# Graph attention layer: x kept on the chip between the key/value and the query projection

## The chip, the core and the metric

The kernel runs on one core of one Trainium2 chip. The metric is the time of one execution on the device in microseconds; three runs of the kernel before gave 2624.13, 2625.4 and 2628.64 us, median 2625.4 us. The engines are named as in the profile: PE is TensorE (PEld its weight loads), DVE VectorE, ACT ScalarE, POOL GpSimd, SP SyncE, which here only starts DMAs. Each engine works through its own program; they meet at semaphores, and at a barrier where one block of the program ends and the next begins.

## The reference

A graph of 6,250 nodes with 256 features and 100,000 edges (src, dst), the edges sorted by dst. Layer 0 is an attention over the edges with 8 heads, a residual, a layer norm and a feed-forward part; layer 1 takes the mean of the rows of the neighbours. Cut to what matters here:

```python
q = (feat @ Wq).reshape(N, H, D)
k = (feat_c @ Wk).reshape(N, H, D)
v = (feat_c @ Wv).reshape(N, H, D)
e = einsum('ehd,ehd->eh', k[edge_src], q[edge_dst]) / sqrt(H * D)
m = segment_max(e, edge_dst); p = exp(e - m[edge_dst])
z = segment_sum(p, edge_dst); a = p / z[edge_dst]
ft2 = segment_sum(v[edge_src] * a[:, :, None], edge_dst)
rst = _layernorm(ft2.reshape(feat.shape) + feat, ln_g, ln_b)
...                       # feed-forward part, then
x = _layernorm(x + rst)
agg = segment_sum(x[src], dst) / max(counts, 1)
x = _layernorm(x + relu(agg @ W.T + b))
```

All three projections are products of the same x with parts of one weight matrix. The kernel gets x a second time transposed (`xT`, 256 x 6,400 with padding), since TensorE wants the contracted dimension on the partitions.

## The kernel before

The nodes are cut into 50 windows (blocks) of 128, in the code `WINS_PAD`. Four stages follow each other, each a block of the program with a barrier behind it.

**Front** (`front`, 0 to 112 us). `project(lo, hi)` computes keys and values of block w on PE: two products of 128x128 by 128x512 in fp32 (each shows as two matmul records), into one of two PSUM banks; `copy` on ACT moves them into the SBUF tile `kv_sb`, and SP stores them in chunks of `QB` = 5 blocks to the table `kv_rows` in HBM. x comes in chunks as well, 640 KB each, two of them in SBUF: SP's `chunk(c)` is `store(c)` and behind it `load(c + 2)`, so that load c + 2 starts once chunk c is projected and copied. Each load waits for nothing else but the queue. Beside it, in the gaps of PE, the tables that steer the edge stage are made from the edge list. `kv_sb`, the two chunks of x (`xt`), the k and v weights and the scratch tiles of the sort lie in `nodes`, a tile of 51 x 384 fp32 a partition that is free in this stage. At the end SP waits for the tables and for the last stores of kv rows, and then comes to the barrier:

```python
sp.wait_ge(tables_out, 112)
sp.wait_ge(kv_stored[0], 16 * CHUNKS // 2)
sp.wait_ge(kv_stored[1], 16 * CHUNKS // 2 + 16)
```

**Edge attention** (`edge_attention`, to about 1,215 us). It begins with the queries. SP loads the q weights and x again, chunk by chunk, into `kv` rows of the ring that are not yet used (`q_w`, `q_xt`). For each block PE makes two products of 128x128 by 128x256 in fp32 into one of four PSUM banks; ACT rounds the result to bf16 (`q_highs`), DVE subtracts (`q_lefts`), ACT rounds the rest (`q_mids`) and DVE subtracts again (`q_lows`): three bf16 planes of a block lie in 384 words of `nodes`, from word (w + 1) * 384. Seven times, behind blocks 5, 11, 17, ..., 41, ACT makes a one-hot matrix of a group for the edge laps in between (`measure_hot`, `mark_hot`). When all planes are there, PE clears the banks and the laps begin: 52 laps of 4 groups of 4 edge tiles. POOL gathers the kv rows of each tile with one indirect DMA, 16 in a lap, 832 in all, into a ring of `KV_RING` = 10 groups; a group's place is free again when PE has summed it. Before the first lap POOL can gather ahead, but the last two places of the ring, `LATE_PLACE` = 8 and 9, hold x, the q weights and `q_left` until the last block is done:

```python
if isinstance(n, int) and LATE_PLACE <= n < KV_RING:
    pool.wait_ge(q_lows, WINS_PAD)
```

So it gathers 8 groups (32 DMAs), waits for `q_lows`, gathers two groups more, and then waits until group 0 is summed.

**Feed-forward** (`node_ffn`, to about 1,614 us) and **mean of the neighbours** (`edge_mean`, to the end, 784 gathers on POOL) follow; the change doesn't touch them.

Of the kernel before, what the change touches and what calls it, by code (L numbers as in the profile page):

```python
# [12 lines left out]
P = 128  # L13
# [5 lines left out]
FC = F // P  # L19
# [35 lines left out]
LATE_PLACE = 8  # L55
# [53 lines left out]
def build(nc, x, xT, edges, wqkv, ln_g, ln_b, w1, b1, alpha, w2, b2, wT, bl, out):  # L109
    with ExitStack() as top:  # L110
# [22 lines left out]
        e.turns = e.sem("turns")  # L133
        with ExitStack() as life:
# [44 lines left out]
LAST_STORE = QB - 2  # L179


def front(nc, e):

    assert WINS_PAD % QB == 0 and CHUNKS % 2 == 0 and Q_SCALE == 2.0 ** -4
    with ExitStack() as ctx:
        ed = e.ed
        room = [0]

        def carve(rows, cols, dt):

            at, room[0] = room[0], room[0] + cols
            return e.nodes[:].bitcast(dt)[0:rows, at:at + cols]

        xt = carve(P, 2 * FC * QB * P, F32).rearrange("p (b c n) -> p b c n", b=2, c=FC)
        w_kv = carve(P, FC * 2 * F, F32).rearrange("p (c n) -> p c n", c=FC)
        kv_sb = carve(P, 2 * QB * 2 * F, F32).rearrange("p (b m f) -> p b m f", b=2, m=QB)
        tile_next = carve(TROWS, P, I32)
# [27 lines left out]
        assert room[0] <= (1 + WINS_PAD) * NW  # L225
# [45 lines left out]
        edges_in = e.sem("edges_in")  # L271
        falls_d = e.sem("falls_d")
# [4 lines left out]
        kv_stored = [e.sem("kv_stored0"), e.sem("kv_stored1")]  # L277
# [187 lines left out]
        def _(sp):  # L465
            def load(c):

                wait(sp, projected, (c - 1) * QB)
                sp.dma_start(xt[:, c % 2], xT_v[:, :, c * QB * P:(c + 1) * QB * P]).then_inc(xt_in[c % 2], 16)
# [15 lines left out]
            load(1)  # L485
            sort_on_sync(sp)
# [30 lines left out]
            sp.wait_ge(kv_stored[0], 16 * CHUNKS // 2)  # L517
            sp.wait_ge(kv_stored[1], 16 * CHUNKS // 2 + 16)
# [53 lines left out]
        def _(dve):  # L572
# [164 lines left out]
            step(dve.tensor_tensor(end_diag[:], e.ident_f[:].unsqueeze(1).unsqueeze(1).to_broadcast([P, 2, SC, P]),  # L737
# [1596 lines left out]
```

## Time and profile before

| | before |
|---|---|
| median of 3 runs | 2625.4 us |
| profiled execution, its own time | 2624.5 us |
| its span | 2622.9 us |
| PE / DVE / ACT / POOL busy | 2101.4 / 1768.6 / 1407.3 / 1598.9 us |
| TensorE's mean granted clock | 0.90 of full |

The shares of busy time are means over four stages with different limits, so they don't tell what one stage waits for. The rows further down are therefore read by stage: the timeline (start, length, engine, line, operation, and in brackets how long the engine had been idle and what ended that), the list of waits, and the table of stretches. 1.00 in the column of the granted clock is 2.4 GHz, 0.50 is 1.2 GHz. All times count from the start of the span.

### The profile page before, as it was taken

Reading aid. Unit: us, or ns where it says so; the run is one execution under the profiler, and the core shown is the slowest. Engines: PE = TensorE matmul, PEld = TensorE weight load, DVE = VectorE, ACT = ScalarE, POOL = GpSimd, SP = SyncE. Lnnn points to the kernel's source line nnn. Section 1 sums busy time; section 2 is a strip of 40 time slices with the busy share of each in tenths; the row PEclk is TensorE's granted clock in tenths of the full one; section 3 lists DMA queues with packets and bytes.
Section 4 is the critical chain, followed back from the end, with each engine's and each line's share of the span. In section 5 each row is a group of like instructions: output and inputs, shape, how many; then the busy total and the mean of one; then the engine's idle time right before and its main releaser. Section 6 shows DMA issues by size and latency. Waiting matters only on the chain. (4 is left out here: it accounts for less than half of the span.)

```text
span 2622.9 us, 53047 instructions
## 1 busy us (share of the span) xinstructions
PE 2101.4 (80%) x10262; PEld 1511.4 (58%) x10263; DVE 1768.6 (67%) x3834; ACT 1407.3 (54%) x3612; POOL 1598.9 (61%) x1695
## 2 busy tenths in 40 slices
PE   8889999998998998996999995566666666666565
PEld 3466666666665666664888884444444444544443
DVE  4278888888887888886899996344445444444443
ACT  3356666666666666664555543444445444444443
POOL 2236777777777777772111113777777777777774
PEclk9999999999999999998999997777878778877877
DMA  6757777777777777773111111333333333333332
GB/s 213 264 193 219 243 239 246 240 239 239 244 241 236 239 242 233 240 239 109 30 36 36 36 44 57 106 108 111 114 111 110 112 112 111 110 112 112 111 111 84
DMA packets 160843, 408.52 MB, mean 156 GB/s; under 512 B 38844, under 2 KB 61099, under 8 KB 160655
## 3 DMA queue, kind: packets, MB, share of 16 engines
q0 software_dynamic: 106496, 328.31, 41.6%
q1 hardware_dynamic: 54159, 77.95, 9.3%
q8 instruction: 88, 1.44, 0.2%
q14 instruction: 100, 0.82, 0.1%
HBM read 377.42 MB, written 28.72 MB: 155 GB/s over the span
## 5 line engine op out<-in xcount | busy, mean ns | idle before, releaser
L1161 POOL DMA_INDIRECT kv<-kv_rows,stage x832 | 788.8, 948 | 352.9 <-issue 271.9
L1745 POOL DMA_INDIRECT r_buf<-x_rows,r_stage x784 | 744.8, 950 | 243.3 <-issue 218.4
L1889 PE MATMUL ps_mean<-r_buf,nodes 128*128 x1664 | 569.8, 503 | 376.7 <-SPq L1688 283.4
L1889 PEld LDWEIGHTS ps_mean<-r_buf,nodes 128*128 128x128 f32 x1664 | 395.3, 248 | 533.8 <-issue 465.8
L1826 DVE TENSOR_TENSOR nodes<-nodes,ps_mean 128x256 f32 x832 | 350.5, 421 | 491.7 <-PE ps_mean L1889 390.2
L1520 PE MATMUL ps_sum<-kv,hot_m 128*128 128x265 f32 x1664 | 525.3, 410 | 43.7 <-DVE ps_sum L1394 33.4
L1217 ACT ACTIVATE nodes<-ps_sum x832 | 327.0, 393 | 328.9 <-PE ps_sum L1520 220.5
L1768 ACT ACTIVATE nodes<-iota_f,neg_loc 128x128 f32<-128x128 f32 x832 | 264.8, 389 | 312.4 <-PE ps_mean L1889 306.5
L1504 PE MATMUL ps_q<-nodes,hot_t 128*128 x2496 | 369.8, 280 | 31.0 <-issue 23.5
L1504 PEld LDWEIGHTS ps_q<-nodes,hot_t 128*128 128x128 bf16 x2496 | 239.8, 96 | 189.7 <-issue 102.7
L1301 DVE TENSOR_TENSOR kv<-kv,ps_q 128x512 f32<-128x512 f32 x416 | 273.9, 679 | 102.4 <-PE ps_q L1504 99.8
L1520 PEld LDWEIGHTS ps_sum<-kv,hot_m 128*128 128x128 f32 x1664 | 254.0, 192 | 122.9 <-issue 67.0
L1103 DVE TENSOR_TENSOR kv<-kv,ps_lap 128x1024 f32<-128x1024 f32 x208 | 251.9, 1212 | 11.6 <-issue 10.7
L1309 DVE TENSOR_REDUCE score<-kv 128x32 f32<-128x1024 f32 x208 | 252.0, 1211 | 0.1
L1483 PE MATMUL ps_sum<-zero_b 128*128 128x265 bf16 x836 | 232.4, 279 | 1.8 <-DVE nodes L1438 1.8
L2051 POOL DMA_DIRECT2D x_rows<-x_all x25 | 18.0, 722 | 295.5 <-DVE x_all L2180 282.4
L2279 PE MATMUL ps_f<-w_sb,hid 128*128 128x256 f32 x784 | 177.2, 379 | 0.8 <-DVEq L2110 0.8
L2267 PE MATMUL ps_h<-rst_t,w_sb 128*128 128x256 f32 (+1 forms) x800 | 176.4, 379 | 1.8 <-issue 1.0
L2267 PEld LDWEIGHTS ps_h<-rst_t,w_sb 128*128 128x128 f32 x800 | 150.8, 192 | 24.1 <-issue 3.8
L2279 PEld LDWEIGHTS ps_f<-w_sb,hid 128*128 128x128 f32 x784 | 147.0, 190 | 20.2 <-DVEq L2110 1.2
L1192 ACT ACTIVATE hot_t<-loc_all,neg_part 128x512 bf16<-128x512 bf16 x208 | 148.2, 712 | 0.0
L1772 ACT ACTIVATE nodes<-nodes 128x512 f32<-128x512 f32 x208 | 131.0, 630 | 6.6
(263 smaller groups left out, 2281.2 us busy)
## 6 DMA issues: line engine op xcount, KB each, us to landing
loc_all<-loc_rows SPq DMA_DIRECT2D x52, 512.0 KB, 5.5
kv<-kv_rows,stage POOLq DMA_INDIRECT x832
r_buf<-x_rows,r_stage POOLq DMA_INDIRECT x784, 2.7
kv_rows<-nodes SPq DMA_DIRECT2D x9, 1280.0 KB, 5.7
nodes<-in_xT SPq DMA_DIRECT2D x10, 640.0 KB, 7.5
kv<-in_xT SPq DMA_DIRECT2D x10, 640.0 KB, 6.4
x_all<-in_x SPq DMA_DIRECT2D x24, 256.0 KB, 2.6
x_rows<-x_all POOLq DMA_DIRECT2D x24, 256.0 KB, 2.5
```

What stands on the lines that cost most here:

```text
L1161: pool.indirect_dma_start(out=kv[:, place(par, g), j, 0:2 * F], out_offset=None, in_=e.kv_rows[:, :], in_offset=bass.IndirectOffsetOnAxis( ...
L1217: act.activation(e.nodes[:, bass.ds(win * NW, AW)], ps_sum[:, bass.ds(bank * BANK, AW)], ACT.Copy).then_inc(moved_out, 1)
L1301: dve.tensor_tensor(rows, rows, ps_q[:, half], ALU.mult).then_inc(multiplied, 1)
L1309: dve.tensor_reduce(score[:, par % 2, :, g * GS:(g + 1) * GS].rearrange("p h j -> p j h"), kv[:, place(par, g), :, 0:F].rearrange("p j (h ...
L1504: mm = pe.matmul(ps_q[:, half, j % 2, :], hot_t[:, par % 2, g, j, :], e.q_planes[:, bass.ds(win * (PLANES * F) + (PLANES + k) * F, F)], st ...
L1520: pe.matmul(ps_sum[:, bass.ds(own * BANK, AW)], hot_m[:, g % 2, j, :], kv[:, place(par, g), j, F:RW], start=False, stop=True, skip_group_c ...
L1745: pool.indirect_dma_start(out=r_buf[:, at * F:(at + 1) * F], out_offset=None, in_=e.x1_rows[:, :], in_offset=bass.IndirectOffsetOnAxis(ap= ...
L1768: ins = act.activation(hot[:, g % 2, j, :], e.iota_f[:], ACT.Abs, bias=e.neg_loc[:, bass.ds(n * GS + j, 1)])
L1826: dve.tensor_tensor(dst, dst, ps_sum[:, g % 2, j, :], ALU.add).then_inc(added, 1)
L1889: pe.matmul(ps_sum[:, g % 2, j, :], hot[:, g % 2, j, :], r_buf[:, bass.ds(at * F, F)], start=True, stop=True).then_inc(summed, 1)
L2267: mm = pe.matmul(ps_h[:, hc % 4, 0:nw * P], w1_sb[:, c, hc * P:(hc + 1) * P], rst_t[:, par, c, 0:nw * P], start=(c == 0), stop=(c == FC - 1))
L2279: mm = pe.matmul(ps_f[:, w, 0:F], hid[:, par, hc, w * P:(w + 1) * P], w2_sb[:, hc, :], start=(hc == 0), stop=(hc == HC - 1))
```

## The change

x stays in `nodes`. The ten chunks get places of their own in the last 50 x 256 words (`e.xt`, from word `XT_AT` = 6784), so the query projection reads what the key/value projection read. Because a block's two halves of features now lie side by side, a chunk is loaded by two DMAs, one for each half, in pieces of 128 fp32 (512 B) where one DMA moved pieces of 640 (2,560 B). The q weights come early in the front into `e.q_w` (one half in the first words of `nodes`, the other in a tile that later holds `node_hot`); the queue of SP has no loads of x left in the edge stage. The planes of block w overwrite x of blocks that are already projected. `kv_sb` lies ahead of x, and since planes reach it from block `STORE_FREE` = 3 on, ACT waits there for the stores of kv rows. SP no longer waits for them at the front's end; POOL does so ahead of its first gather. The places of the ring before `LATE_PLACE` = 9 may now be filled before the queries are done (36 gathers, not 32). The scratch of the sort moves to a tile `scratch`, which `end_diag`, `end_key` and `picked` share later.

```diff
-LATE_PLACE = 8
+LATE_PLACE = KV_RING - 1
+XT_AT = (1 + WINS_PAD) * NW - WINS_PAD * F
+PLANES_APART = XT_AT - 2 * QB * 2 * F
+STORE_FREE = PLANES_APART // NW - 1
...
+        e.xt = e.nodes[:, XT_AT:].rearrange("p (w c n) -> p w c n", c=FC, n=P)
+            q_w1 = e.sb("q_w1", [P, F], F32, life)
+            e.q_w = [e.nodes[:, 0:F], q_w1[:]]
...
                 wait(sp, projected, (c - 1) * QB)
-                sp.dma_start(xt[:, c % 2], xT_v[:, :, c * QB * P:(c + 1) * QB * P]).then_inc(xt_in[c % 2], 16)
+                for k in range(FC):
+                    sp.dma_start(e.xt[:, c * QB:(c + 1) * QB, k, :],
+                                 xT_v[:, c * QB:(c + 1) * QB, k, :]).then_inc(xt_in[c % 2], 16)
...
             load(1)
+            for k in range(FC):
+                sp.dma_start(e.q_w[k], e.wqkv[k * P:(k + 1) * P, 2 * F:3 * F]).then_inc(e.q_w_in, 16)
...
             sp.wait_ge(tables_out, 112)
-            sp.wait_ge(kv_stored[0], 16 * CHUNKS // 2)
-            sp.wait_ge(kv_stored[1], 16 * CHUNKS // 2 + 16)
...
-                        pe.wait_ge(xt_in[c % 2], 16 * (c // 2 + 1))
+                        pe.wait_ge(xt_in[c % 2], 16 * FC * (c // 2 + 1))
...
-            sp.dma_start(q_w, e.wqkv.rearrange("(c p) n -> p c n", p=P)[:, :, 2 * F:3 * F]).then_inc(q_in[0], 16)
-            load_q(0)
-            load_q(1)
             load_loc(0, 0)
             load_cut(0, 0)
             load_loc(0, 1)
-            for c in range(2, CHUNKS):
-                load_q(c)
             edge_laps(sp, turn)
...
-                    if isinstance(n, int) and LATE_PLACE <= n < KV_RING:
+                    if isinstance(n, int) and n == LATE_PLACE:
                         pool.wait_ge(q_lows, WINS_PAD)
...
+            pool.wait_ge(e.kv_stored[0], 16 * CHUNKS // 2)
+            pool.wait_ge(e.kv_stored[1], 16 * CHUNKS // 2 + 16)
             edge_laps(pool, turn)
...
             for w in range(WINS_PAD):
+                if w == STORE_FREE:
+                    act.wait_ge(e.kv_stored[0], 16 * CHUNKS // 2)
+                    act.wait_ge(e.kv_stored[1], 16 * CHUNKS // 2 + 16)
                 act.wait_ge(q_projected, w + 1)
...
+            pe.wait_ge(e.q_w_in, 16 * FC)
             for w in range(WINS_PAD):
-                c, m = w // QB, w % QB
-                if m == 0:
-                    pe.wait_ge(q_in[c % 2], 16 * (c // 2 + 2 - c % 2))
                 wait(pe, q_lefts, w - BANKS + 1)
                 for k in range(FC):
-                    mm = pe.matmul(q_bank(w), q_xt[:, c % 2, k, m * P:(m + 1) * P], q_w[:, k, :],
+                    mm = pe.matmul(q_bank(w), e.xt[:, w, k, :], e.q_w[k],
                                    start=(k == 0), stop=(k == FC - 1))
```

SP's queue at the boundary of the two blocks, before (`L185` ends the front's block, `L1111` begins the edge stage's):

```order
L473 DMA kv_rows<-nodes 128x3x512 [waits kv_copied]
L473 DMA kv_rows<-nodes 128x2x512 [waits kv_copied]
L185 UNCONDITIONAL_BRANCH [waits kv_stored1,kv_stored0,tables_out]
L1111 UNCONDITIONAL_BRANCH [waits barrier_Pool_Activation_PE_DVE_SP_release]
L1138 DMA kv<-in_wqkv 128x2x256
L1136 DMA kv<-in_xT 128x2x640 x2
L1116 DMA loc_all<-loc_rows 128x2048
L1123 DMA cut_in<-cut_rows 128x1x129
L1116 DMA loc_all<-loc_rows 128x2048
L1136 DMA kv<-in_xT 128x2x640 [waits q_projected] x8
```

and after:

```order
L484 DMA kv_rows<-nodes 128x3x512 [waits kv_copied]
L484 DMA kv_rows<-nodes 128x2x512 [waits kv_copied]
L193 UNCONDITIONAL_BRANCH [waits tables_out]
L1117 UNCONDITIONAL_BRANCH [waits barrier_Pool_Activation_PE_DVE_SP_release]
L1122 DMA loc_all<-loc_rows 128x2048
L1129 DMA cut_in<-cut_rows 128x1x129
L1122 DMA loc_all<-loc_rows 128x2048
```

The wait for the stores and eleven loads are gone, and the rows of `loc_all`, which ACT's first one-hot matrix needs, stand first. In the front, SP's queue for a chunk was

```order
L473 DMA kv_rows<-nodes 128x5x512 [waits kv_copied]
L469 DMA nodes<-in_xT 128x2x640 [waits projected]
L506 DMA cut_rows<-cut 128x7x129 [waits tab_d]
L508 DMA win_rows<-win_at 1x896 [waits tab_a]
L473 DMA kv_rows<-nodes 128x5x512 [waits kv_copied]
```

and is now, with one DMA more behind each store:

```order
L484 DMA kv_rows<-nodes 128x5x512 [waits kv_copied]
L479 DMA nodes<-in_xT 128x5x128 [waits projected]
L479 DMA nodes<-in_xT 128x5x128
L519 DMA cut_rows<-cut 128x7x129 [waits tab_d]
L521 DMA win_rows<-win_at 1x896 [waits tab_a]
```

The order of work on PE, DVE, ACT and POOL stays as it was; there only waits and tiles change.

## Rows read from the trace of the kernel before

**Rows 1.** Table of stretches: length, busy time and count by engine, granted clock, DMA share, GB/s.

```profile
177.00:1215.00 1038.00, 955.87 (x6073) 654.48 (x6072) 888.08 (x1555) 685.25 (x1740) 757.22 (x800) 0.99 0.76 232
1614.00:2622.00 1008.00, 630.90 (x1958) 455.54 (x1958) 461.73 (x1127) 445.80 (x1185) 744.75 (x784) 0.78 0.38 109
```

**Rows 2.** Waits between 300 and 1,100 us: total us, times, longest.

```profile
POOL kv L1161 <- issue: 178.8, 587, 0.3
POOL kv L1161 <- PE ps_sum L1520: 18.8, 49, 3.0
```

**Rows 3.** Timeline: POOL's first gather, and the two behind long waits.

```profile
112.98 0.97 POOL L1161 DMA_INDIRECT kv<-kv_rows,stage  x1 [58.26 <-ACT stage L1181]
...
177.31 0.94 POOL L1161 DMA_INDIRECT kv<-kv_rows,stage  x1 [23.34 <-issue]
...
201.97 0.94 POOL L1161 DMA_INDIRECT kv<-kv_rows,stage  x1 [14.96 <-issue]
```

**Rows 4.** Timeline at the boundary of front and edge stage.

```profile
108.03 0.60 ACT L787 ACTIVATE nodes<-ps_kv 128x512 f32<-128x512 f32 x1 [1.12 <-PE ps_kv L842]
108.65 0.37 SPq L473 DMA_DIRECT2D kv_rows<-nodes  x1
111.90 0.37 SPq L1138 DMA_DIRECT2D kv<-in_wqkv  x1
...
116.41 4.21 PE L1592 MATMUL ps_sum<-kv 128*128 128x256 f32 x9 [8.42 <-DMA kv<-in_xT]
```

**Rows 5.** The last store of kv rows, from its start to its landing.

```profile
DMA to landing us min/median/max: 2.8/2.8/2.8
```

**Rows 6.** Timeline of the query projection on PE, and the clearing of the banks behind it.

```profile
155.26 4.58 PE L1592 MATMUL ps_sum<-kv 128*128 128x256 f32 x20 [1.97 <-DMA kv<-in_xT]
...
160.50 8.90 PE L1592 MATMUL ps_sum<-kv 128*128 128x256 f32 x40 [0.66 <-DMA kv<-in_xT]
...
170.17 4.58 PE L1592 MATMUL ps_sum<-kv 128*128 128x256 f32 x20 [0.77 <-DMA kv<-in_xT]
...
176.60 0.63 PE L1483 MATMUL ps_sum<-zero_b 128*128 128x265 bf16 x4 [1.84 <-DVE nodes L1438]
```

**Rows 7.** Timeline of the front: where x was waited for.

```profile
7.17 1.19 PE L842 MATMUL ps_kv<-nodes 128*128 128x512 f32 x1 [7.17 <-DMA nodes<-in_xT]
...
30.50 0.70 PE L842 MATMUL ps_kv<-nodes 128*128 128x512 f32 x1 [0.85 <-DMA nodes<-in_xT]
...
90.55 0.30 PEld L842 LDWEIGHTS ps_kv<-nodes 128*128 128x128 f32 x2 [0.93 <-DMA nodes<-in_xT]
```

**Rows 8.** Timeline: loads of chunks 4 and 6, and the PE runs in which they are used.

```profile
42.26 0.53 SPq L469 DMA_DIRECT2D nodes<-in_xT  x1
46.17 12.28 PE L842 MATMUL ps_kv<-nodes 128*128 128x512 f32 x28
...
62.78 0.53 SPq L469 DMA_DIRECT2D nodes<-in_xT  x1
...
73.12 9.18 PE L842 MATMUL ps_kv<-nodes 128*128 128x512 f32 x21
```

**Rows 9.** Start to landing of the load at 42.26, and of that at 62.78.

```profile
DMA to landing us min/median/max: 8.2/8.2/8.2
...
DMA to landing us min/median/max: 7.4/7.4/7.4
```

**Rows 10.** Stretches with one kind of transfer: a store in 516 B pieces, a load in 2,560 B.

```profile
77.90:78.90 1.00, 1.00 (x4) 0.52 (x3) 0.00 (x0) 0.43 (x1) 0.00 (x0) 1.00 1.10 326
96.50:97.50 1.00, 1.00 (x3) 0.38 (x2) 0.00 (x0) 0.11 (x1) 0.00 (x0) 1.00 1.03 412
```

**Rows 11.** Page, part 3: SP's DMA queue, packets, MB, share of 16 engines' span.

```profile
q1 hardware_dynamic: 54159, 77.95, 9.3%
```

**Rows 12.** Stretches behind the boundary, for the granted clock.

```profile
111.00:121.00 10.00, 4.59 (x11) 3.65 (x12) 0.87 (x4) 1.50 (x6) 6.19 (x7) 0.50 0.80 262
...
134.80:176.50 41.70, 34.37 (x154) 28.31 (x152) 28.65 (x80) 33.53 (x91) 14.91 (x15) 1.00 0.65 217
```

More of the change, by code:

```diff
@@ L179 @@
 LAST_STORE = QB - 2
+XT_AT = (1 + WINS_PAD) * NW - WINS_PAD * F
+PLANES_APART = XT_AT - 2 * QB * 2 * F
+STORE_FREE = PLANES_APART // NW - 1
+assert NW + FC * 2 * F + P <= PLANES_APART and NW >= F and XT_AT + (WINS_PAD - 1) * F >= WINS_PAD * NW
 def front(nc, e):
@@ L186, in front @@
         ed = e.ed
+        scratch = e.sb("scratch", [P, 3 * 2 * SLOTS_TAB], F32, ctx)
         room = [0]
@@ L191, in carve @@
             at, room[0] = room[0], room[0] + cols
[L192 to L197, printed above, removed]
+            return scratch[:].bitcast(dt)[0:rows, at:at + cols]
+        w_kv = e.nodes[:, NW:NW + FC * 2 * F].rearrange("p (c n) -> p c n", c=FC)
+        tile_next = e.nodes[:].bitcast(I32)[0:TROWS, NW + FC * 2 * F:NW + FC * 2 * F + P]
+        kv_sb = e.nodes[:, XT_AT - 2 * QB * 2 * F:XT_AT].rearrange("p (b m f) -> p b m f", b=2, m=QB)
         falls = carve(TROWS, TPR * P, F32).rearrange("r (t p) -> r t p", p=P)
@@ L253, in front @@
         key = e.sb("key", [P, SC, P], F32, ctx)
-        end_diag = e.sb("end_diag", [P, 2, SC, P], F32, ctx)
-        end_key = e.sb("end_key", [P, 2, SLOTS_TAB], F32, ctx)
-        picked = e.sb("picked", [P, 2, SLOTS_TAB], F32, ctx)
+        end_diag = scratch[:, 0:2 * SLOTS_TAB].rearrange("p (e c n) -> p e c n", e=2, c=SC)
+        end_key = scratch[:, 2 * SLOTS_TAB:4 * SLOTS_TAB].rearrange("p (e n) -> p e n", e=2)
+        picked = scratch[:, 4 * SLOTS_TAB:6 * SLOTS_TAB].rearrange("p (e n) -> p e n", e=2)
         own_key = e.sb("own_key", [P, 2, SLOTS_TAB // LAP], F32, ctx)
@@ L271, in front @@
         edges_in = e.sem("edges_in")
+        e.q_w_in = e.sem("q_w_in")
         falls_d = e.sem("falls_d")
@@ L838, in project @@
                     if m == 0:
-                        pe.wait_ge(xt_in[c % 2], 16 * (c // 2 + 1))
+                        pe.wait_ge(xt_in[c % 2], 16 * FC * (c // 2 + 1))
                     wait(pe, kv_copied, w - 1)
                     for k in range(FC):
-                        mm = pe.matmul(ps_kv[:, w % 2, :], xt[:, c % 2, k, m * P:(m + 1) * P], w_kv[:, k, :],
+                        mm = pe.matmul(ps_kv[:, w % 2, :], e.xt[:, w, k, :], w_kv[:, k, :],
                                        start=(k == 0), stop=(k == FC - 1))
@@ L1131, in turn @@
                     load_loc(*following(i, par, 2))
-            def load_q(c):
-                wait(sp, q_projected, (c - 1) * QB)
-                sp.dma_start(q_xt[:, c % 2], xT_v[:, :, c * QB * P:(c + 1) * QB * P]).then_inc(q_in[c % 2], 16)
-            sp.dma_start(q_w, e.wqkv.rearrange("(c p) n -> p c n", p=P)[:, :, 2 * F:3 * F]).then_inc(q_in[0], 16)
-            load_q(0)
-            load_q(1)
             load_loc(0, 0)
@@ L1225, in mark_first @@
                 act.sem_inc(e.turns, 1)
-                act.activation(node_hot[:], e.iota_f[:], ACT.Abs,
+                act.activation(node_hot, e.iota_f[:], ACT.Abs,
                                bias=e.neg_first_loc[:, bass.ds(lap, 1)]).then_inc(first_far, 1)
                 act.wait_ge(first_far, lap + 1)
-                act.activation(node_hot[:], node_hot[:], ACT.Relu, bias=1.0, scale=-1.0).then_inc(first_marked, 1)
+                act.activation(node_hot, node_hot, ACT.Relu, bias=1.0, scale=-1.0).then_inc(first_marked, 1)
             def drop_factor(i, par):
@@ L1548, in drop_nodes @@
                 pe.wait_ge(first_marked, lap_no(i, par) + 1)
-                pe.matmul(node_drop, node_hot[:], head_drop[:], start=True, stop=True).then_inc(node_dropped, 1)
+                pe.matmul(node_drop, node_hot, head_drop[:], start=True, stop=True).then_inc(node_dropped, 1)
             def turn(i, par, left):
```

28 lines of the change are left out of this document (12 added, 16 removed).

## The prediction

> **What bounds the kernel now.** I read the table of stretches first, since the page's shares mix four stages. The laps of the edge stage run from 177 to 1,215 us and the last stage from 1,614 us to the end [rows 1]. In the laps POOL looks idle a quarter of the time, but the list of waits shows what that is: 587 pauses of 0.3 us between one gather and the next ("issue"), 178.8 us in all, against 18.8 us in which POOL waited for PE [rows 2]. A gather lasts 0.94 to 0.97 us [rows 3]; with its pause that is 1.25 us, and 16 of them make 20.0 us a lap. In the 800 us of [rows 2] that leaves almost nothing over: POOL's stream of gathers sets the pace of the laps. So a change ahead of them is worth what it brings forward in that stream, and what a faster PE or DVE does inside the laps is worth nothing. The last stage has its 784 gathers in a row too, and is only shifted.
>
> Ahead of the laps POOL is not the bound. It starts at 112.98, issues 32 gathers, stands still for 23.34 us until 177.31 (places 8 and 9 of the ring are held by x, the weights and `q_left`), issues eight more, and stands again for 14.96 us until 201.97, where group 0 has been summed [rows 3]. From there on 792 gathers follow nearly without a hole. Hence everything hangs on when group 0 is summed, and that on when the last query plane is ready and PE clears the banks: 176.60 [rows 6].
>
> Back from there: PE's first query matmul is at 116.41, 8.42 us after its last one of the front, and it waited for x [rows 4]. Later it waits for x again ahead of chunks: 1.97, 0.66, 0.77 us in the three runs shown [rows 6]. The front itself is bound by PE, apart from 7.17 us at its start, 0.85 us ahead of chunk 2 and about 0.7 us ahead of chunk 8 (0.93 less the 0.24 that PEld always idles there) [rows 7].
>
> **The boundary.** SP issues the last store at 108.65 for 0.37 us [rows 4]; it lands 2.8 us behind its start, at 111.45 [rows 5], and the next block's first DMA starts 0.45 us later, at 111.90 [rows 4]. Without the wait SP is at the barrier at 109.02, so the next block starts at 109.47: 2.4 us gained. The same wait now stands at two places. On ACT, ahead of block 3, all its later copies queue behind it, and DVE and PE's banks wait for those; but PE has block 3 projected only 3.5 us after its own start, and the store lands 2.0 us after the barrier. On POOL the first gather comes at about the landing, close to its 112.98 of now. Neither costs anything as long as the last store lands within some 3.5 us; were it as late as a loaded queue makes a chunk's load, 8.2 us [rows 9], ACT would lose about 4 us. I take zero.
>
> **The query projection.** x and the weights are there. PE does 40 records (10 blocks) in 8.90 us and 20 records in 4.58 [rows 6]: 0.216 us a record, 0.864 us a block. ACT's one-hot matrices fall into the run of 40 as well and didn't interrupt it, so four banks are enough cover. 50 blocks: 8.90 + 160 x 0.216 = 43.5 us. Behind PE's last record (170.17 + 4.58 = 174.75) DVE and ACT needed 1.85 us to the clearing at 176.60 [rows 6]; kept. No row shows how soon PE starts behind a barrier when its data is there: between 0.1 and 1 us, I take 0.3. Clearing: 109.47 + 0.3 + 43.5 + 1.85 = 155.1, against 176.60: **21.5 us** gained, the boundary's 2.4 included. The one-hot matrix behind block 5 needs `loc_all`, which now stands first in SP's queue; it is wanted some 6 us after the barrier and a 512 KB row set needs less than the 8.2 us of a loaded queue: zero to 2 us, half of which four banks absorb. I take zero.
>
> **POOL.** From the landing at about 113.2 the 36 gathers that are now free need 45 us, to 158; the planes are ready at 155 to 157. So the hold vanishes, all 40 are issued by 165, and POOL then waits for group 0, as now, but 21.5 us earlier. The groups that lap 0 multiplies first were gathered in the first 30 us. The four gathers more ahead of the hold are thus worth nothing by themselves.
>
> **The front pays.** A chunk's 640 KB now go as 1,280 pieces of 512 B over 16 engines, 80 each, in place of 256 pieces of 2,560 B. The nearest rows: a load in 2,560 B pieces ran at 412 GB/s at a share of 1.03, that is 400 at 1.00, and a store in 516 B pieces at 326 at 1.10, that is 296 [rows 10]. 655,360 B take 1.64 us at 400 and 2.21 us at 296: 0.57 us more a load. From the other side: below, 0 (a load might suffer less than a store); above, the mean packet of SP's queue took 9.3% x 16 x 2,622.9 / 54,159 = 72 ns [rows 11], and 80 of those make 5.8 us, 4.1 us more. I take 0.6, since the 516 B row is the nearest in size. It is paid where PE waits for x already: at the start, at chunk 2 and at chunk 8 [rows 7]; each delay shifts all behind it, so they add: **1.7 us**. Elsewhere there is slack: chunk 4's load lands at 42.26 + 8.2 = 50.5 [rows 8, 9] and its first record is the 13th of the run at 46.17, at 51.3 (12 x 0.43), 0.9 us later; chunk 6's lands at 70.2 and is wanted at 73.12, 2.9 us later [rows 8, 9]. The second issue on SP costs 0.5 us of SP, behind a store that keeps the engines busy for longer. The q weights (256 KB) go in a quiet time. The scratch tile moves addresses only.
>
> The Trainium skill ("DMA: Bandwidth & Descriptors", section "Why small descriptors are slow (HBM only)") gives each packet a fixed overhead of about 3 cycles beside its 32-byte beats: 19 for 16 at 512 B, 83 for 80 at 2,560 B, some 15% more a byte. By that rule a load would cost an estimated 0.24 us more, and the sum be 1 us better. The rows at 296 and 400 GB/s show 35%, so the trace charges more than the page.
>
> **Sum.** 21.5 - 1.7 = 19.8 us. The profiled execution took 2624.5 us (its span 2622.9 and 1.6 around it), 0.9 below the median of 2625.4. 2624.5 - 19.8 = 2604.7, and on the median 2605.6; I say **2606 us**.
>
> **Rivals.**
> 1. TensorE's clock falls at the boundary as before. Behind PE's idle 8.42 us it stood at 0.50 for the ten us from 111 to 121 (1.2 GHz) [rows 12]. If that happened again, ten us would do five us' work: 5 us lost, 2611. Against it: PE's idle time will be about 1.8 us, and behind the idle 1.97 us at 155.26 [rows 6] the clock stayed at 1.00 (2.4 GHz) [rows 12].
> 2. The pieces cost the queue's mean, 72 ns [rows 11]. Then each load takes 4.1 us more: three times in full, 3.2 at chunk 4 and 1.2 at chunk 6 beyond their slack, 16.7 us. The gain shrinks to 4.8: 2620.6. For it: that mean includes a busy memory. Against: its packets have 1,439 B on average.
> 3. The other side: a 512 B piece costs an engine as much as one of 2,560 B (1.64 x 16 / 256 = 102 ns). The load takes 8.2 us, 6.5 more: 3 x 6.5 + 5.6 + 3.6 = 28.7 us, less 21.5: 2632.6, slower by 7. It decides from about 5 us more a load (15 + 4.1 + 2.1 = 21.2), 83 ns a piece. Against it speaks the row at 326 GB/s: at 83 ns a piece 16 engines would move only 99 GB/s.
> 4. The laps don't shift whole: POOL's stream starts earlier but PE's laps fall behind it, say by a 3 to 7 us stretch at the low clock; or a late store or `loc_all` holds ACT. 2608 to 2613.
>
> **How the numbers follow.** Forecast 0.72 (2603 to 2609); rival 1 0.10; rival 4 0.08; rival 2 0.05; rival 3 0.05. Range 2602 to 2613: it takes in the forecast's bounds (piece cost 0: 2604, less 2 for the scatter of the runs) and rivals 1 and 4. About 5 us (0.2%) is what a measurement can tell from no change. Faster: 0.72 + 0.10 + 0.08 and a little of rival 2, 0.91; within 0.2%: 0.04; slower: 0.05.
>
> **What would show it.** Right: the first block's last copy on ACT ends at 108.6 + 1.7 = 110.3; the next block starts 0.8 us later; PE's query run has no waits for a DMA and its 200 records stand in 43.5 us at granted clock 1.00; the banks are cleared at about 157; POOL has no hold after its 32nd or 36th gather, and its 41st starts at about 182; from there to the end every time is about 20 us earlier. Wrong: waits for x in the front above 0.7 us each beyond those of now; a clock of 0.50 behind the boundary; ACT idle ahead of block 3 or of its first one-hot matrix; POOL's 41st gather early but the last gather not.

## The result, and the profile after

The changed kernel takes 2605.6 us (median of four runs, 2602.47 to 2607.99), the kernel before on the same chip 2624.94 us: a ratio of 0.9926, 95% interval 0.9914 to 0.9937. Two later measurements gave 0.9927 (0.9913 to 0.994) and 0.9931 (0.9917 to 0.9945). So it is faster by 18 to 19 us; forecast were 2606 us and 19.8.

The profiled execution was the slowest of its four (2607.99 us, span 2606.4), so its own end shows only 16.5 of them. I read it in the order of the prediction, from the front to the laps. First SP's queue on the page, which answers to [rows 11] (packets, MB, share of 16 engines):

```profile
q1 hardware_dynamic: 61855, 71.39, 8.9%
```

x goes over once less (6.56 MB), but in more pieces: 12,800 of 512 B in place of twice 2,560 of 2,560 B, 7,680 more. Next the timeline of the front, where x is waited for (start, length, engine, line, operation, idle before and what ended it):

```profile
8.24 11.52 PE L853 MATMUL ps_kv<-nodes 128*128 128x512 f32 x20 [8.24 <-DMA nodes<-in_xT]
...
32.26 5.42 PE L853 MATMUL ps_kv<-nodes 128*128 128x512 f32 x12 [1.08 <-DMA nodes<-in_xT]
...
47.93 12.69 PE L853 MATMUL ps_kv<-nodes 128*128 128x512 f32 x28
...
93.44 9.82 PE L853 MATMUL ps_kv<-nodes 128*128 128x512 f32 x22 [0.81 <-DMA nodes<-in_xT]
```

The first of these rows is the run of chunk 0's 20 records; before, it was

```profile
7.17 11.06 PE L842 MATMUL ps_kv<-nodes 128*128 128x512 f32 x20 [7.17 <-DMA nodes<-in_xT]
```

Against this and [rows 7, 8] PE starts 1.07 us later, and its first run is 0.45 us longer. Chunk 2 adds 0.24 us (a wait of 1.08 for 0.85), chunk 4 0.30 and the records behind it 0.10 (both lie in the run of 28 records, 12.69 us long for 12.28), and by chunk 8 PE is 2.89 us late in all; chunk 8's own part is 0.71 us. The boundary, answering to [rows 4]:

```profile
111.02 0.60 ACT L798 ACTIVATE nodes<-ps_kv 128x512 f32<-128x512 f32 x1 [1.12 <-PE ps_kv L853]
112.45 0.35 SPq L1122 DMA_DIRECT2D loc_all<-loc_rows  x1
112.49 0.67 PE L1591 MATMUL ps_sum<-nodes 128*128 128x256 f32 x2 [1.50 <-PEq L193]
112.53 0.43 ACT L1179 ACTIVATE stage<-src_idx 128x16 int32<-128x16 int32 x3 [0.91 <-PEq L193]
...
115.37 1.13 POOL L1157 DMA_INDIRECT kv<-kv_rows,stage  x1 [58.72 <-DMA kv_rows<-nodes]
```

The last copy ends at 111.62, and the edge stage starts 0.83 us later; from the start of the last copy to the first query matmul it was 8.38 us [rows 4] and is 1.47. POOL's first gather waits for the store now, 2.9 us into the block. The query run and the clearing, first from the table of stretches, then from the timeline, answer to [rows 6, 12]:

```profile
112.50:122.50 10.00, 10.00 (x47) 8.81 (x48) 6.59 (x19) 8.09 (x25) 5.60 (x6) 1.00 0.91 278
112.50:156.00 43.50, 43.39 (x200) 37.87 (x200) 33.45 (x98) 40.75 (x115) 31.18 (x32) 1.00 0.79 232
```

```profile
157.74 0.63 PE L1484 MATMUL ps_sum<-zero_b 128*128 128x265 bf16 x4 [1.84 <-DVE nodes L1439]
```

200 records stand in 43.39 us, without a hole, at clock 1.00. The clearing has moved from 176.60 to 157.74, 18.9 us. POOL's timeline, answering to [rows 3]:

```profile
165.83 0.95 POOL L1157 DMA_INDIRECT kv<-kv_rows,stage  x1 [0.31 <-issue]
184.45 0.95 POOL L1157 DMA_INDIRECT kv<-kv_rows,stage  x1 [17.67 <-issue]
```

These are the 40th and the 41st gather with nothing between them: the hold of 23.34 us is gone and one wait is left, for the summing of group 0. From there on the lead stays nearly the same (17.5 us at the 41st gather, 16.6 at the last one of the edge stage, 16.5 at the end), and the laps look as before [rows 1, 2]:

```profile
157.00:1196.00 1039.00, 954.19 (x6061) 653.12 (x6061) 887.79 (x1554) 684.93 (x1737) 757.53 (x800) 0.99 0.77 232
1596.00:2606.00 1010.00, 624.17 (x1958) 452.61 (x1958) 461.76 (x1127) 446.21 (x1186) 745.87 (x784) 0.80 0.38 109
```

```profile
POOL kv L1157 <- issue: 180.7, 593, 0.3
POOL kv L1157 <- PE ps_sum L1521: 17.5, 43, 3.3
```

### The profile page after: what moved, and what is told of

Its sections match the earlier page's. It is cut to its first block and busy times, and to the rows that moved or that the text cites. A ratio compares the mean times of both kernels' runs of the same rounds, so it can differ in the third digit from the quotient of the medians.

```text
span 2606.4 us, 53040 instructions
## 1 busy us (share of the span) xinstructions
PE 2089.3 (80%) x10262; PEld 1506.0 (58%) x10263; DVE 1766.9 (68%) x3834; ACT 1407.9 (54%) x3612; POOL 1601.7 (61%) x1695
## 5 line engine op out<-in xcount | busy, mean ns | idle before, releaser
L1888 PE MATMUL ps_mean<-r_buf,nodes 128*128 x1664 | 561.1, 497 | 385.1 <-SPq L1687 309.4
L1505 PE MATMUL ps_q<-nodes,hot_t 128*128 x2496 | 370.3, 280 | 32.9 <-issue 25.2
L1302 DVE TENSOR_TENSOR kv<-kv,ps_q 128x512 f32<-128x512 f32 x416 | 273.9, 679 | 105.3 <-PE ps_q L1505 102.5
L1109 DVE TENSOR_TENSOR kv<-kv,ps_lap 128x1024 f32<-128x1024 f32 x208 | 252.0, 1212 | 11.1 <-issue 10.1
```

The source lines that it names most:

```text
L1109: return eng.tensor_tensor(rows, rows, exps, ALU.mult)
L1302: dve.tensor_tensor(rows, rows, ps_q[:, half], ALU.mult).then_inc(multiplied, 1)
L1505: mm = pe.matmul(ps_q[:, half, j % 2, :], hot_t[:, par % 2, g, j, :], e.q_planes[:, bass.ds(win * (PLANES * F) + (PLANES + k) * F, F)], st ...
L1888: pe.matmul(ps_sum[:, g % 2, j, :], hot[:, g % 2, j, :], r_buf[:, bass.ds(at * F, F)], start=True, stop=True).then_inc(summed, 1)
```

## The experiments

Two theories stood after this. Mine: the barrier wait and the loads were worth what the prediction says; the front loses by the size of the pieces, at the places where PE waits for x; the gathers carry every microsecond of it to the end. Against it: the front loses by the second DMA of each chunk; it is the ring's extra place that helps; or PE sets the pace of the laps. All times below are read from the timelines of each run's profile, in us. "Front" is from PE's first kv product to the end of its last, "block 5 on" the part of it from the 21st record (the first of chunk 1), "clear" the clearing of the banks, "41st" and "last" gathers of the edge stage.

| run | PE starts | front | block 5 on | first query | clear | 41st | last | end |
|---|---|---|---|---|---|---|---|---|
| before | 7.2 | 100.8 | 89.7 | 116.41 | 176.60 | 201.97 | 1195.5 | 2622.9 |
| after | 8.2 | 102.7 | 91.2 | 112.49 | 157.74 | 184.45 | 1178.9 | 2606.4 |
| after_again | 9.0 | 102.5 | 91.1 | 112.99 | 158.24 | 183.63 | 1179.4 | 2609.0 |
| after_third | 7.5 | 103.0 | 91.1 | 112.09 | 157.34 | 181.65 | 1175.9 | 2605.0 |
| e1 | 7.2 | 100.6 | 89.9 | 114.42 | 173.22 | 198.26 | 1190.8 | 2619.4 |
| e2 | 7.4 | 102.2 | 91.1 | 113.54 | 160.47 | 185.48 | 1180.3 | 2607.9 |
| e4 | 7.5 | 102.2 | 91.1 | 111.23 | 156.47 | 181.77 | 1176.3 | 2607.7 |
| e3 | 7.0 | 101.1 | 90.5 | 109.64 | 154.88 | 180.27 | 1175.9 | 2605.2 |
| e6 | 6.9 | 100.7 | 90.4 | 109.17 | 154.42 | 179.69 | 1173.6 | 2603.1 |
| e5 | 7.3 | 98.7 | 88.2 | 107.57 | 152.82 | 177.90 | 1173.5 | 2601.3 |
| e7 | 7.2 | 99.0 | 88.2 | 107.77 | 153.01 | 178.01 | 1174.8 | 2605.7 |
| e7_again | 7.3 | 98.5 | 88.2 | 107.39 | 152.64 | 177.85 | 1172.1 | 2599.5 |
| e8 | 8.1 | 101.6 | 91.2 | 111.14 | 156.39 | 183.02 | 1174.4 | 2597.2 |
| e9 | 8.4 | 104.0 | 93.1 | 113.92 | 159.17 | 183.49 | 1178.1 | 2605.2 |

The difference of "front" and "block 5 on", the first 20 records, is 10.3 to 11.9 us. The first 3 to 7 of these records stand 0.85 us apart and the others 0.43, as at the lower and the higher level of the clock, but the column of the granted clock shows 1.00 all through, so the cause is not shown. The first 20 records take 10.4 to 11.9 us in the six profiles with 512 B and the old order, and 10.3 to 11.1 in the six with 2,560 B: most of this is scatter. "Block 5 on" is free of it, and tells more of the loads.

### The barrier's wait, alone and put back

The kernel before, with only the wait moved from SP to POOL and to ACT (ahead of block 8, the first whose planes reach `kv_sb` there):

```diff
-            sp.wait_ge(kv_stored[0], 16 * CHUNKS // 2)
-            sp.wait_ge(kv_stored[1], 16 * CHUNKS // 2 + 16)
...
+            pool.wait_ge(e.kv_stored[0], 16 * CHUNKS // 2)
+            pool.wait_ge(e.kv_stored[1], 16 * CHUNKS // 2 + 16)
...
+                if w == 8:
+                    act.wait_ge(e.kv_stored[0], 16 * CHUNKS // 2)
+                    act.wait_ge(e.kv_stored[1], 16 * CHUNKS // 2 + 16)
```

> The kernel before, with one part of the change alone: SP does not wait for the last stores of kv rows at the front's end; POOL waits for them ahead of its first gather and ACT ahead of block 8. x is still loaded twice. My account: the boundary is worth what SP waited, 2.4 us; the loads of x start 2.4 us earlier and everything behind shifts: 2622.5 us, the edge stage's first instruction at 109.5 us. Rival (the loads then run beside the last store and land later, or the queries were bound by the loads' rate alone): below 1 us, 2624 to 2625.

Measured: 2621.92 us against 2627.61, ratio 0.9983 (0.9974 to 0.9992). In the timeline of the boundary, the last store, the first load of the next block and the first query record:

```profile
108.45 0.37 SPq L474 DMA_DIRECT2D kv_rows<-nodes  x1
109.27 0.37 SPq L1137 DMA_DIRECT2D kv<-in_wqkv  x1
...
114.42 2.08 PE L1596 MATMUL ps_sum<-kv 128*128 128x256 f32 x4 [6.63 <-DMA kv<-in_xT]
```

The load starts 0.82 us behind the store where it was 3.25 [rows 4]: 2.4 us less. Of that 1.8 us reach the first query record, and the query run is 1.4 us shorter as well, its loads having started earlier: 3.2 us from the front's end to the clearing. The ratio says 4.5 (2.1 to 6.8). So the edit is worth its 2.4 us, and perhaps one or two more by the loads behind it, which I did not isolate.

The changed kernel, with SP's wait put back:

```diff
             sp.wait_ge(tables_out, 112)
+            sp.wait_ge(kv_stored[0], 16 * CHUNKS // 2)
+            sp.wait_ge(kv_stored[1], 16 * CHUNKS // 2 + 16)
```

> The changed kernel with SP's wait for the stores put back (those on POOL and ACT stay, and no longer bind). My account: 2.4 us more, 2608.0, and nothing else. PE's idle time at the boundary grows from 1.50 to about 3.9 us. Rival of the clock: behind idle 4.04 us in the kernel before (127.5 to 131.6 us) the granted clock fell to 0.5 for 3.4 us; if it falls here too, 1.7 us more are lost (2609.7), or 5 us more if it stays low for ten (2613).

Measured: 2611.57 us, ratio 0.9942 (0.9928 to 0.9955); the changed kernel beside it (after_again) 2609.12, 0.9927. From the front's end to the clearing it takes 50.9 us against 46.7. The first row below is of the timeline, the others of the table of stretches:

```profile
113.54 0.67 PE L1593 MATMUL ps_sum<-nodes 128*128 128x256 f32 x2 [3.96 <-PEq L193]
```

```profile
113.50:117.60 4.10, 4.06 (x11) 3.29 (x12) 0.95 (x4) 1.50 (x6) 2.31 (x3) 0.58 0.63 165
113.50:158.70 45.20, 45.09 (x200) 39.06 (x200) 33.42 (x98) 40.70 (x115) 33.65 (x35) 0.96 0.77 229
```

PE idles 2.46 us longer, and then the clock is 0.58 in the first 4.1 us, so the same 200 records need 45.09 us, 1.7 more. The expectation's rival of the clock came true, and "nothing else" in my account was wrong. Taking the wait away thus paid twice in this kernel: its own 2.4 us, and a fall of the clock (to its lower level, 1.2 GHz) that came behind a stop of 3.96 us and did not behind one of 1.50 us. The 4.1 us come through as 2.5 by the medians and 3.9 by the ratios; the intervals don't separate these.

### The ring's place

The changed kernel, again holding both places 8 and 9 back:

```diff
-                    if isinstance(n, int) and n == LATE_PLACE:
+                    if isinstance(n, int) and LATE_PLACE - 1 <= n < KV_RING:
```

> The changed kernel with POOL held for the query planes ahead of both last places of the ring (32 gathers before the planes, as in the kernel before, not 36). My account: the four gathers are worth nothing, since POOL waits 17.7 us for group 0 anyway: 2605.6 +- 1. POOL holds from about 156 to 158.4 us, and its 41st gather stands where it stood. Rival (part of the gain comes from POOL running on): 2 to 5 us slower than the changed kernel.

Measured: 2608.37 us, ratio 0.9926 (0.9913 to 0.994); the changed kernel beside it 0.9927. POOL then has one pause at the 33rd gather and is done with 40 at 167:

```profile
157.19 0.94 POOL L1157 DMA_INDIRECT kv<-kv_rows,stage  x1 [1.67 <-issue]
...
181.77 0.95 POOL L1157 DMA_INDIRECT kv<-kv_rows,stage  x1 [14.86 <-issue]
```

The 41st gather waits for group 0 either way. The place is worth nothing that the runs could show, as stated in the prediction.

### What the front pays for

Three edits to the changed kernel. e3: nine of the ten chunks are loaded by one DMA each in pieces of 2,560 B (the last keeps its layout block by block, so that the planes may overwrite it). e6: the same pieces, but two DMAs a chunk. e5: pieces and DMAs as in the changed kernel, but each load is issued ahead of the store of the chunk before it.

```diff
 # e3
+                if c < CHUNKS - 1:
+                    sp.dma_start(e.xt_whole[:, c], xT_whole[:, :, c * QB * P:(c + 1) * QB * P]).then_inc(xt_in[c % 2], 16)
 # e6
+                    if c < CHUNKS - 1:
+                        sp.dma_start(e.xt_whole[:, c, k], xT_whole[:, k, c * QB * P:(c + 1) * QB * P]
+                                     ).then_inc(xt_in[c % 2], 16)
 # e5
             def chunk(c):
-                store(c, 0, QB)
                 if c + 2 < CHUNKS:
                     load(c + 2)
+                store(c, 0, QB)
```

> The changed kernel, but chunks 0 to 8 of x are loaded by one DMA each in pieces of 2,560 B as in the kernel before (a chunk's two halves of features lie apart, 640 columns each); chunk 9 keeps its two DMAs in 512 B pieces. My account: the front no longer pays for the pieces, PE starts at 7.2 us in place of 8.24, the waits at chunks 2, 4 and 8 are those of the kernel before (0.85, 0, 0.7), and the edge stage starts 2.5 to 3 us earlier (109.5 to 110): 2602.8 us. Rival (the front's delay came from where x lies or from contention, not from the loads): 2605.6.

> As the kernel with one load a chunk (2,560 B pieces for chunks 0 to 8), but each chunk's halves are loaded by a DMA of their own. Tells the piece from the second DMA. If the size of the pieces makes the delay, this stands with the one-load kernel: PE starts at 7.2 to 7.4, the edge stage at 109.5 to 110, 2602.8 us. If the second DMA does (its issue of 0.5 us on SP, its own end), it stands with the changed kernel: PE at 8.2, the edge stage at 112.4, 2605.6. A mixture: the start shows the second DMA (0.5 us) and the later chunks, where the store covers the issue, show none of it.

> The changed kernel with SP issuing load c + 2 ahead of store c, which it may since no load overwrites x any longer. My account: a load landed 8 to 9 us behind its issue since it queued behind the store's 4 us; ahead of it, it lands in about 4 us, and PE's waits at chunks 4 and 8 (0.3 and 1.4 us) go; chunk 2's is gated by the edge rows and shrinks. 1.5 to 3 us less: 2603 us. Rival (the stores are late instead, and ACT waits for its buffer): the stores land at 7 us behind their issue, against a chunk's 8.7, so it should not bind; if it did, 0 to 3 us slower than the changed kernel.

Measured: e3 2606.88 us, ratio 0.9919 (0.9905 to 0.9932); e6 2606.43, 0.9924 (0.9911 to 0.9938); e5 2606.62, 0.9921 (0.9907 to 0.9934). Expected were 22 to 23 us below the kernel before; the medians are 20.7 to 21.1 below, which the intervals allow. The totals don't separate the three; the fronts do. In the lists of waits, what PE waited for x in the front (total us, times, longest), of before, after, e6, e5:

```profile
PE ps_kv L842 <- DMA nodes<-in_xT: 8.0, 2, 7.2
```

```profile
PE ps_kv L853 <- DMA nodes<-in_xT: 10.1, 3, 8.2
```

```profile
PE ps_kv L864 <- DMA nodes<-in_xT: 8.2, 4, 6.9
```

```profile
PE ps_kv L853 <- DMA nodes<-in_xT: 7.3, 1, 7.3
```

With large pieces the front takes 101.1 us by one DMA a chunk and 100.7 by two, against 101.6 to 103.0 (mean 102.4) in six profiles with 512 B pieces and the same order. From block 5 on it is 90.5 and 90.4 us against 91.05 to 91.20: the cost lies in the pieces, a second DMA costs nothing, and large pieces give 0.6 to 0.7 us there (the last chunk still comes in small ones). In e5 only the start's wait is left, and the front is 98.7 us, from block 5 on 88.2, although its pieces are small. The DMA issues between 14 and 100 us, of after and of e5 (count, KB each, median us from issue to landing), say why:

```profile
nodes<-in_xT SPq DMA_DIRECT2D x16, 320.0 KB, 7.3
```

```profile
nodes<-in_xT SPq DMA_DIRECT2D x16, 320.0 KB, 3.9
```

More than the pieces it was the store of 1,280 KB ahead of each load that made it late: issuing the load first gives 2.9 us from block 5 on. With the load first the size of the pieces no longer shows: e7, below, has large ones and 88.2 us too.

The fourth edit asks for the law of the pieces. e9: each chunk by four DMAs in pieces of 256 B.

```diff
                 for k in range(FC):
-                    sp.dma_start(e.xt[:, c * QB:(c + 1) * QB, k, :],
-                                 xT_v[:, c * QB:(c + 1) * QB, k, :]).then_inc(xt_in[c % 2], 16)
+                    for h in range(2):
+                        half = slice(h * P // 2, (h + 1) * P // 2)
+                        sp.dma_start(e.xt[:, c * QB:(c + 1) * QB, k, half],
+                                     xT_v[:, c * QB:(c + 1) * QB, k, half]).then_inc(xt_in[c % 2], 16)
```

> Edit to the changed kernel: each chunk of x is loaded by four DMAs in pieces of 256 B (two in pieces of 512 B there). Theory one (a piece costs an engine a fixed part of about 9 ns and 0.037 ns a byte, from the pieces of 512 and 2,560 B in the traces): 160 pieces an engine at about 18 ns take 2.9 us against 2.2, 0.7 us more a load, paid at the start and at chunks 2, 4 and 8: the front is 2.5 to 3 us longer than the changed kernel's 102.2 to 102.8 us, about 105 to 105.5, and the run 2 to 3 us slower. Rival (a second and further DMA costs as such, by its own start, not by its pieces): two more DMAs cost as much as the first one more did, if anything, and e6, where two DMAs in large pieces cost nothing, speaks against it; then the front grows by under 1 us. Other rival: below 512 B a piece costs as much as one of 512 B (28 ns): 160 x 28 ns = 4.5 us, 2.3 us more a load, the front 9 us longer or more.

Measured: 2606.58 us, ratio 0.9922 (0.9905 to 0.9938), its front 104.0 us. Rates while only a load runs, in half microseconds of the tables of stretches; first the changed kernel with 512 B, then e9 with 256 B (the last two columns are DMA share and GB/s):

```profile
99.00:99.50 0.50, 0.50 (x2) 0.19 (x1) 0.00 (x0) 0.49 (x1) 0.00 (x0) 1.00 1.15 347
99.50:100.00 0.50, 0.50 (x3) 0.21 (x2) 0.00 (x0) 0.00 (x0) 0.00 (x0) 1.00 1.16 346
```

```profile
99.50:100.00 0.50, 0.50 (x3) 0.26 (x2) 0.00 (x0) 0.00 (x0) 0.00 (x0) 1.00 1.24 280
100.00:100.50 0.50, 0.50 (x3) 0.26 (x2) 0.00 (x0) 0.38 (x1) 0.00 (x0) 1.00 1.27 291
```

Divided by the share that is 300 and 228 GB/s, beside 400 for 2,560 B [rows 10]. Over 16 engines the record of a piece of 256, 512, 2,560 B is then 18.0, 27.3, 102.4 ns long: on one line, 8.7 ns a piece and 0.0366 ns a byte. But a share above 1.00 means that the records of pieces on one engine overlap, the more the smaller they are (1.03, 1.15, 1.25). What the engines moved is 412 GB/s in pieces of 2,560 B, 347 in 512 B and 286 in 256 B: a piece every 99.4, 23.6 and 14.3 ns, about 4.8 ns a piece and 0.037 ns a byte. By this a load takes 1.59, 1.89 and 2.30 us, and the small pieces cost 0.30 and 0.41 us a load, not 0.55 and 0.69. So a piece law of theory one's form held, with a fixed part of 9 ns in the length of the records and of about 5 ns in the bytes moved, and the rival that a 256 B piece costs 28 ns fell. The front was 1.6 us above the mean of the six, and not 2.5 to 3; from block 5 on it was 1.9 us longer than theirs. PE's start (8.4) lies within the 7.3 to 9.0 of the kernels with 512 B; against the changed kernel chunks 2, 4 and 8 cost 0.5, 0.7 and 0.5 us more, and the first 20 records 0.6 us less. The total, expected 2 to 3 us slower, shows nothing of it.

The Trainium skill ("DMA: Bandwidth & Descriptors", section "Why small descriptors are slow (HBM only)") has 3 cycles of overhead beside 8, 16 or 80 beats; by that rule 256 B would cost an estimated 16% more a byte than 512 B, and 512 B 14 to 15% more than 2,560 B. The same section of the Trainium skill adds 32 bytes of descriptor metadata to each DMA operation, one beat more; with it the estimates are 20% and 19%. By the bytes moved the trace has 21% and 19%, which agrees; the lengths of the records have 32% and 33%, since they overlap.

### What sets the pace of the laps

The changed kernel, its picks of q made from two of the three bf16 planes (the third plane's matmuls are left out of the computation):

```diff
-                    for k in range(PLANES):
+                    for k in range(PLANES - 1):
...
-                                       start=(k == 0), stop=(k == PLANES - 1))
+                                       start=(k == 0), stop=(k == PLANES - 2))
```

> Edit to the changed kernel: in the edge laps PE picks q for each group from two of its three bf16 planes; the matmuls of the third plane are left out, a third of what PE spends on the picks (about 370 us of PE in the laps of the profiled run). My theory: POOL's gathers, 16 in a lap at about 1.25 us, set the pace of the laps, so 120 us less work on PE moves the end by less than 5 us; the stretch from the 41st gather to the last of the stage stays at 993 to 997 us. Rival: PE sets the pace of the laps; then that stretch is some 100 us shorter (about 880 us), and the run about 2500 us. If it is in between, the pace changes hands from lap to lap.

Measured: 2600.23 us, ratio 0.9899 (0.9883 to 0.9916). The page's group of these matmuls, of after and of e8 (busy us, mean ns | idle before it):

```profile
L1505 PE MATMUL ps_q<-nodes,hot_t 128*128 x2496 | 370.3, 280 | 32.9 <-issue 25.2
```

```profile
L1505 PE MATMUL ps_q<-nodes,hot_t 128*128 x1664 | 269.3, 282 | 37.6 <-issue 19.4
```

And the stretch from the 41st gather to the last, of after and of e8:

```profile
184.40:1178.90 994.50, 919.36 (x5855) 630.15 (x5854) 850.87 (x1491) 668.92 (x1696) 749.04 (x792) 0.99 0.79 239
```

```profile
183.00:1174.40 991.40, 839.37 (x5080) 560.97 (x5078) 854.20 (x1496) 675.43 (x1703) 749.47 (x792) 0.98 0.79 239
```

101 us less in this group (80 us less of PE's busy time in the stretch) took 3 us from the stretch, and 5 more from the part behind the last gather: there PE works off what lies in the ring, and its last pick starts 3.7 us behind the last gather where it was 9.1. The whole is 7 to 8 us by the ratios and the spans, above the 5 I had named, and the stretch is 991.4 us where I had named 993 to 997. Both are far from the rival's 100: POOL's gathers set the pace of the laps.

### The best version

e7 joins the diffs of e3 and e5: one load in 2,560 B pieces, issued ahead of the store. after_again and after_third are the changed kernel itself, measured again beside the experiments.

> Both: one load a chunk in 2,560 B pieces, issued ahead of the store. My account: PE starts at 7.2, and waits for x nowhere but there and at chunk 2; the edge stage starts at about 109 us, 3.5 us before that of the changed kernel: 2602 us, 23 below the kernel before. Rival: the laps give part of it back, 2604 to 2605.

> The changed kernel once more, beside the three others on the same chip. My account (2.4 us from the boundary, 19 us from the queries' loads, less 3 us that the front pays) expects about 2605.6 us again, 19.3 below the kernel before, and in the profile the clearing of the banks at 157 to 158 us and POOL's 41st gather 25 to 27 us behind it. If the gain were a matter of one chip, the ratio to the kernel before would move beyond 0.9914 to 0.9937.

> The changed kernel once more, in five rounds, on the same chip as the next run. Ratio to the kernel before 0.9915 to 0.9935, as in its two measurements (0.9926 and 0.9927); the front 102.2 to 102.8 us long, the banks cleared 46.7 us after the last copy of keys and values.

> e7 again (one load a chunk in pieces of 2,560 B, issued ahead of the store of the chunk before), in five rounds beside the changed kernel. Theory: what the front gives comes through to the end, since POOL's stream of gathers starts as much earlier; the banks are cleared 3.5 to 5 us earlier than in the changed kernel, and the median is 3 to 5 us lower (ratio to before about 0.0015 lower). Rival: the laps give it back (the gathers run slower, or PE catches up less behind the clearing), and the medians are within 1.5 us.

Measured: e7 2606.67 us, ratio 0.9915 (0.9902 to 0.9929), beside e3, e5 and e6, from which its total does not differ by more than the intervals; that is 20.9 us below the kernel before, where 23 were expected. Beside the changed kernel, five runs each: e7_again 2601.48 us (2600.83 to 2602.82), ratio 0.9913 (0.9899 to 0.9927); after_third 2606.43 (2605.05 to 2609.5). The two sets of runs don't overlap, and the medians differ by 5.0 us; the clearing is 4.7 earlier. So e7 beats both kernels, and the rival, that the laps give it back, fell in this measurement. Not all of the 5.0 us is the edit's: of the 4.7, 2.9 come from block 5 on, as in e5, and 1.6 from the first 20 records, which differ by 1.5 among the six profiles with one and the same front. In these two profiles 3.8 us are left at the 41st gather and at the last, and 5.5 at the end, since the last stage, from its first gather to the end, took 1009.9 us and in after_third 1011.8 (1009.9 to 1013.3 over eight profiles). By the ratios of all measurements e7 is 3 to 5 us ahead of the changed kernel, with intervals that overlap. The changed kernel's own repeats came as expected in their ratios and in the time from the front's end to the clearing, 46.75 us; after_third's front, 103.0 us, lay above the 102.8 named, and after_again's clearing, 158.24, above 158. Two rows on where it is tight, ACT's waits in the front for PE and for the store:

```profile
ACT nodes L808 <- PE ps_kv L863: 63.9, 46, 8.5
ACT nodes L808 <- DMA kv_rows<-nodes: 1.9, 1, 1.9
```

The store is the late one now, once, by 1.9 us, though PE stops for x only at its start.

## Why the prediction was right, point by point

**The boundary: right.** Forecast: next block 0.8 us behind the last copy's end, 2.4 us gained. Read: 0.83; e1 and e2 give 2.4 and 2.46 us in SP's and PE's rows. Neither of the two places to which the wait moved cost anything: in the changed kernel ACT has no wait for a store, and POOL's 2.9 us are absorbed.

**The query run: right.** Forecast 43.5 us without a wait for a DMA, at clock 1.00; read 43.39. PE started 0.04 us behind the block's first DMA and not 0.3. The tail was 1.85, as forecast. ACT's first one-hot matrix didn't hold the run up.

**POOL: right.** No hold, one wait for group 0. The 41st gather came at 184.45, not at about 182: 0.7 us of it since the clearing was at 157.74 and not at about 157, the rest in the first lap (rival 4, below).

**The front: the mis-sized term.** Forecast 1.7 us, read 3.0 (the last copy at 111.02 against 108.03). The price, 0.57 us a load from a store's row, is 0.55 for the load's own rows worked out in the same way (655,360 B at 300 and at 400 GB/s: 2.18 and 1.64 us). But dividing by a share above 1.00 overrates a small piece: by the bytes moved it is 0.30. In the same way the 35% that the prediction sets against the page is 26% by the bytes moved (412 and 326 GB/s). What failed is "It is paid where PE waits for x already: at the start, at chunk 2 and at chunk 8", at 0.6 each. The profile has 1.07 at the start, 0.45 in the first 20 records, 0.24 at chunk 2, 0.30 at chunk 4, 0.71 at chunk 8 and 0.2 in small parts elsewhere. Chunk 4's slack of 0.9 us was used up, which the working had left free; I think that its load, behind a store and further transfers in the queue, gathers their delays too, but no run takes that apart. PE's start scatters from 7.3 to 9.0 us in eight profiles with pieces of 512 B or less, and lies between 6.9 and 7.3 in the six with 2,560 B. The means, 7.87 us for the seven with 512 B and 7.15, are 0.7 us apart, close to the 0.6; the rest of this profile's 1.07, and the 0.45 behind it, lie within the scatter. From block 5 on the cost is steady: 1.3 to 1.5 us in all six profiles with 512 B and the old order, for a forecast of 1.2. Over these six the front ends 1.6 to 3.5 us later than before, 2.3 in the mean. So the term was right in its kind and, in the mean, 0.6 us too small; the 3.0 of this profile is in part chance. e3 and e6 give 0.6 to 0.7 us of the steady part back and start at 7.0 and 6.9, which shows that the pieces are a cause of it; that the store ahead of the load makes them count at all is shown by e5 and e7, where the part is gone whatever the pieces.

**The sum.** 19.8 forecast at the clearing; read 18.9 = 19.8 - 1.3 (front) + 0.3 (start of the run) + 0.1 (its length). That the gathers carry most of this to the end is shown by e8 and by e7_again. How much arrives scatters: in this profile 18.9 us at the clearing were 17.5 at the 41st gather and 16.5 at the end, while the medians differ by 19.3. So it is partly luck that the median came within 0.4 us of 2606: the runs of the changed kernel spread over 5.5 us.

**The rivals.** Rival 1's condition did not arise (1.5 us of idle time, clock 1.00), but e2 shows that the mechanism is real: behind 3.96 us of idle time the clock fell, and it cost 1.7 us there. Rivals 2 and 3 fell: 27 ns a piece, not 72 or 102. Rival 4 existed in small. In the first lap the clock fell in some runs; the stretches from the clearing to the 41st gather, of after, after_third and e7_again:

```profile
157.80:184.40 26.60, 20.49 (x118) 13.22 (x119) 22.27 (x38) 6.09 (x16) 6.85 (x8) 0.87 0.36 111
```

```profile
157.40:181.60 24.20, 18.00 (x121) 11.73 (x121) 21.37 (x38) 5.46 (x15) 6.87 (x8) 1.00 0.37 105
```

```profile
152.70:177.80 25.10, 18.85 (x121) 12.70 (x121) 21.36 (x38) 5.46 (x15) 6.82 (x8) 0.93 0.36 102
```

At 1.00 the stretch is 24.3 us long (24.3 in e9 too), at 0.93 25.2 and at 0.87 26.7. The mean clock alone doesn't fix it, since the kernel before took 25.4 at 0.87, but it is part of the scatter between executions of one kernel, up to 2.4 us here.

## What to carry to other kernels

When one queue sets the pace of the long stages, find the first item in it that waits for something else, and follow that chain back: only what shortens the chain counts, and it counts nearly in full, even if it lies on other engines (here 18.9 us at the clearing gave 16.5 at the end of the profiles and 19.3 in the medians, while 101 us of matmuls less inside the laps gave 7 to 8). Data kept on the chip pays by the waits it removes rather than by its bytes; check what the new layout does to the size of the pieces, and ask of a load that is late what stands ahead of it in its queue: putting it ahead of a store gained more in the steady part of the front (2.9 us) than large pieces did (0.6 to 0.7), and made the pieces indifferent there. A delay of a shared queue is not paid only where the engine waits today: chunk 4, with 0.9 us of slack for a delay worked out as 0.6, paid too. A busy share above 1.00 is a warning: the records overlap, and dividing a rate by it makes small pieces look dearer than they are. And before you read a single profile against another, look how far a stretch that no edit touches differs between them (here up to 1.5 us in the front's first 20 records).

## What the runs showed of the hardware

- Loads from HBM to SBUF in pieces of 256, 512 and 2,560 B moved 286, 347 and 412 GB/s: one of the 16 engines took a piece every 14.3, 23.6 and 99.4 ns, about 4.8 ns and 0.037 ns a byte. The records of the pieces are longer and overlap (18.0, 27.3 and 102.4 ns, shares of 1.25, 1.15 and 1.03).
- The DMAs of a chunk's load (320 KB each) landed 7.3 us behind their issue (median) with a 1,280 KB store ahead of them in the queue, and 3.9 us when they stood ahead of the store.
- TensorE's clock stayed at 1.00 behind 1.50 us of idle time and fell to the lower level behind 3.96 us (0.58 over the next 4.1 us, 1.7 us lost) and behind the 8.42 us of before (0.50 from 111 to 121 us).
- An engine's first instruction behind the barrier came 0.04 to 0.08 us after the block's first DMA issue.
- Issuing two loads of 1,280 pieces in all took 1.75 us on SP behind most stores (up to 3.63, at 22.28 us), and four with 2,560 pieces 5.18:

```profile
93.71 1.75 SPq L479 DMA_DIRECT2D nodes<-in_xT  x2
```

```profile
94.44 5.18 SPq L481 DMA_DIRECT2D nodes<-in_xT  x4
```

SP is not free in that time. The store ahead keeps the engines busy for longer (its 1,280 KB are twice the load), so I think that nothing was held up by it, but no run shows this by itself.
